# Packing rows of SBUF in a recommendation tower: transfers on SP's queue in place of copies

### What is the reference?

```python
def _cin_layer(x_prev, x0, W, b):
    return jnp.einsum('bik,bjk,hij->bhk', x_prev, x0, W) + b[None, :, None]
x1 = _cin_layer(inputs, inputs, W1, b1)
x2 = _cin_layer(x1, inputs, W2, b2)
res = jnp.concatenate([x1, x2], axis=1)
return jnp.sum(res, axis=-1)
...
e = jnp.stack([tbl_0[ids[:, 0]], tbl_1[ids[:, 1]], ..., tbl_25[ids[:, 25]]], axis=1)
z = _L0_rec_ref(e, L0_rec_W1, L0_rec_b1, L0_rec_W2, L0_rec_b2)
h = jnp.concatenate([z, dense_ctx], axis=1)
h = jnp.maximum(h @ W_top1 + b_top1, 0.0)
h = jnp.maximum(h @ W_top2 + b_top2, 0.0)
y = h @ W_top3
```

### Which lines change?

`pack` runs on SP's queue. Each copy between two places of `T`, or from `T` to `across`, becomes a transfer from SBUF to SBUF: 7 for chunk 0 and 12 for chunk 1 of each block. ScalarE and VectorE no longer pack. The transfers of a chunk count on a semaphore of that chunk, those aside (four to `across`, one to a column of `T`) on another. SP sends the result of block b-1 between the two chunks of block b.

```diff
-        def pack(engine, copy, b, c):
+        def pack(queue, b, c):
             own_l, cross_l = HALF * c, HALF * (1 - c)
-            engine.wait_ge(s_T, NG * b + GROUPS * (c + 1))
+            queue.wait_ge(s_T, NG * b + GROUPS * (c + 1))
             if c == 1:
                 alone = T[1][ALONE:ALONE + HALF, HALF:NF, :]
                 for q in range(QUARTERS):
-                    copy(across[q * ROWS:q * ROWS + HALF, :, :], alone[:, q * N_CROSS:(q + 1) * N_CROSS, :])
-                copy(T[0][ALONE:ALONE + HALF, NF, :], alone[:, HALF - 1, :]).then_inc(s_packed, 1)
-            copy(T[c][ALONE:ALONE + tri(SHORT), cross_l:cross_l + SHORT, :],
-                 T[c][0:tri(SHORT), own_l:own_l + SHORT, :]).then_inc(s_packed, 1)
-            if c == 1:
-                engine.wait_ge(s_packed, PACKS * b + 3)
+                    queue.dma_start(across[q * ROWS:q * ROWS + HALF, :, :],
+                                    alone[:, q * N_CROSS:(q + 1) * N_CROSS, :]).then_inc(s_aside, 16)
+                queue.dma_start(T[0][ALONE:ALONE + HALF, NF, :], alone[:, HALF - 1, :]).then_inc(s_aside, 16)
+            queue.dma_start(T[c][ALONE:ALONE + tri(SHORT), cross_l:cross_l + SHORT, :],
+                            T[c][0:tri(SHORT), own_l:own_l + SHORT, :]).then_inc(s_moved[c], 16)
             for l, first, end, slot, row in MOVES:
-                last = copy(T[c][row:row + end - first, l_of(c, slot), :], T[c][first:end, own_l + l, :])
-            last.then_inc(s_packed, 1)
+                if c == 1 and slot < N_OWN:
+                    queue.wait_ge(s_aside, ASIDE * (b + 1))
+                queue.dma_start(T[c][row:row + end - first, l_of(c, slot), :],
+                                T[c][first:end, own_l + l, :]).then_inc(s_moved[c], 16)
...
+            for b in range(BLOCKS):
+                pack(sp, b, 0)
+                if b > 0:
+                    send(b - 1)
+                pack(sp, b, 1)
+            send(BLOCKS - 1)
...
-                pe.wait_ge(s_packed, PACKS * b + 2)
+                pe.wait_ge(s_moved[0], MOVED * (b + 1))
                 add_z2(0, MOVE)
...
-                pe.wait_ge(s_packed, PACKS * b + 3)
+                pe.wait_ge(s_aside, ASIDE * (b + 1))
...
-                pe.wait_ge(s_packed, PACKS * (b + 1))
+                pe.wait_ge(s_moved[1], MOVED * (b + 1))
                 add_z2(1, MOVE, last=True).then_inc(s_z2_ps, 1)
```

More of the change, by code:

```diff
@@ L57, in dlrm_tower @@
              (8, 0, tri(9), 0, 64)]
-    PACKS = 5
+    MOVED = 16 * (1 + len(MOVES))
+    ASIDE = 16 * (QUARTERS + 1)
     PER_CHUNK = N_OWN + HALF
@@ L158, in dlrm_tower @@
         s_fold = sem("s_fold")
-        s_packed = sem("s_packed")
+        s_moved = [sem(f"s_moved{c}") for c in range(NCH)]
+        s_aside = sem("s_aside")
         s_w12t = sem("s_w12t")
@@ L217, in _, with send @@
             sp.dma_start(top[:, :], top_in).then_inc(s_top, 16)
-            for b in range(BLOCKS):
+            def send(b):
                 sp.wait_ge(s_y, b + 1)
                 sp.dma_start(out[b * P:(b + 1) * P, :].rearrange("p o -> o p"), y[:, :]).then_inc(s_out, 16)
+            for b in range(BLOCKS):
[4 more added lines that the diff above has]
+            send(BLOCKS - 1)
             sp.wait_ge(s_out, 16 * BLOCKS)
@@ L316, in _ @@
                     keep_w12(0)
-                    pack(act, nc.scalar.copy, 0, 0)
                 else:
@@ L324, in _ @@
                     keep_w12(1)
-                    pack(act, nc.scalar.copy, 0, 1)
                     act.wait_ge(s_kb2, 1)
@@ L545, in _ @@
                             multiply(b, 2 * (f - LAG) + 1)
[L546 to L549, removed]
                     if f == HALF:
@@ L555, in _ @@
                 multiply(b, NF - 1)
-            pack(dve, nc.vector.tensor_copy, BLOCKS - 1, 0)
-            pack(dve, nc.vector.tensor_copy, BLOCKS - 1, 1)
         @block.tensor
```

### What does the profiler show before the change?

One profiled execution on the slowest core, in us unless ns is written; L12 is line 12 of the kernel. 1 busy time (PEld: TensorE's weight loads), 2 busy tenths in 40 slices (PEclk: granted clock), 3 DMA queues, 4 the chain that ended last, 5 costly groups with the idle time before them and its releaser, 6 DMA issues.

```text
span 170.3 us, 3041 instructions
## 1 busy us (share of the span) xinstructions
PE 136.1 (80%) x1068; PEld 124.1 (73%) x1068; DVE 98.2 (58%) x515; ACT 102.3 (60%) x200; POOL 104.8 (62%) x110
## 2 busy tenths in 40 slices
PE   0299980004998979999999997699979399999995
PEld 0156640004987969998999996699979299999993
DVE  5125799899799615471199935625996463216100
ACT  0977778521479899848668566376381656662022
POOL 4778787777777777777777777777777740000000
PEclk9999998555699985899999999999999759999999
DMA  2996100001110110001111110100010100000000
GB/s 16 361 369 204 18 12 12 12 15 15 18 12 12 15 16 14 14 13 15 15 12 15 13 14 12 15 15 14 15 15 12 14 12 4 0 0 4 0 0 0
DMA packets 5115, 5.80 MB, mean 34 GB/s; under 512 B 2118, under 2 KB 3914, under 8 KB 4972
## 3 DMA queue, kind: packets, MB, share of 16 engines
q0 software_dynamic: 3328, 1.71, 7.3%
q1 hardware_dynamic: 1196, 2.75, 5.0%
q10 hardware_dynamic: 576, 1.15, 1.8%
HBM read 5.60 MB, written 0.00 MB: 33 GB/s over the span
## 4 chain that ended last, share of the span: by engine, by line
POOL 56%; PE 19%; issue 18%; DMA 2%; ACT 2%; POOLq 1%; DVE 0%
POOL emb L236 56%; PE ring L577 7%; PE z_ps L594 4%; PE z_ps L644 3%; PE h_ps L635 3%; DMA emb<-in_tbl,idx 1%; ACT diag L260 1%; DMA idx<-in_ids 1%; POOLq L83 1%; PE h_ps L626 1%; PE z_ps L652 1%; PE z_ps L611 0%; ACT h L296 0%; ACT z L285 0%; ACT y L303 0%
## 5 line engine op out<-in xcount | busy, mean ns | idle before, releaser
L236 POOL DMA_INDIRECT emb<-in_tbl,idx x104 | 104.1, 1001 | 32.8 <-issue 31.4
L577 PE MATMUL ring<-diag,pairs 128*96 128x108 f32 (+1 forms) x512 | 52.6, 266 | 19.3 <-DVE diag L369 15.6
L577 PEld LDWEIGHTS ring<-diag,pairs 128*96 128x96 f32 (+1 forms) x512 | 51.2, 176 | 21.0 <-issue 19.5
L360 DVE STREAM_TRANSPOSE embT<-emb 128x32 f32<-128x32 f32 x104 | 24.6, 238 | 39.8 <-DMA emb<-in_tbl,idx 39.5
L277 ACT COPY room_t<-ring 96x432 f32<-96x432 f32 (+1 forms) x64 | 32.6, 518 | 22.2 <-PE ring L577 22.2
L260 ACT COPY diag<-embT 32x416 f32<-32x416 f32 (+2 forms) x48 | 31.5, 657 | 14.0 <-DVE embT L360 13.5
L377 DVE TENSOR_TENSOR pairs<-embT 128x32 f32<-128x32 f32 (+12 forms) x104 | 37.0, 372 | 2.9 <-PE ring L577 2.6
L594 PE MATMUL z_ps<-room_t,w 124*128 124x128 f32 (+7 forms) x256 | 33.7, 294 | 0.1
L594 PEld LDWEIGHTS z_ps<-room_t,w 124*128 124x128 f32 (+7 forms) x256 | 32.4, 208 | 0.8 <-DVE room_t L203 0.3
L567 PE MATMUL ring<-w1f,room_t 128*128 128x352 f32 x52 | 17.6, 503 | 7.5 <-DVE w1f L517 7.5
L567 PEld LDWEIGHTS ring<-w1f,room_t 128*128 128x128 f32 x52 | 10.9, 211 | 13.7 <-DVE w1f L517 7.5
(11 more groups left out here) (53 smaller groups left out, 87.1 us busy)
## 6 DMA issues: line engine op xcount, KB each, us to landing
emb<-in_tbl,idx POOLq DMA_INDIRECT x104, 2.4
top<-in_top SPq DMA_DIRECT2D x1, 1026.5 KB, 12.2
room_t<-in_w SPq DMA_DIRECT2D x3, 256.0 KB, 5.0
room_t<-in_w ACTq DMA_DIRECT2D x3, 256.0 KB, 6.3
wz_nat<-in_wz SPq DMA_DIRECT2D x1, 640.0 KB, 7.9
w_nat<-in_w ACTq DMA_DIRECT2D x1, 352.0 KB, 4.3
room_t<-in_w SPq DMA_DIRECT2D x1, 128.0 KB
out_y<-y SPq DMA_DIRECT2D x4, 0.5 KB
```

What stands on the lines that cost most here:

```text
L236: nc.gpsimd.indirect_dma_start(emb[b % 2][:, f, :], None, tables[f], bass.IndirectOffsetOnAxis(ap=idx[:, b, f:f + 1], axis=0)).then_inc(s_ ...
L360: nc.vector.transpose(embT[b % 2][:, :, f], emb[b % 2][:, f, :]).then_inc(s_turned, 1)
L577: last = nc.tensor.matmul(ring[n % RING][0:ROWS_OF[c], i * WIDE:(i + 1) * WIDE], pairs[c][:, r, :], diag[:, r, :, :], start=True, stop=True)
```

### What were the times without the change?

| | |
|---|---|
| median of 3 runs | 171.74 us (169.98 to 171.96) |
| profiled execution | 172.11 us, span 170.3 us |
| POOL busy | 104.8 us (62%), 104 gathers of 1001 ns |
| PE busy | 136.1 us (80%) |
| DVE busy | 98.2 us (58%) |
| ACT busy | 102.3 us (60%) |
| chain that ended last | POOL 56%, PE 19%, issue 18%, DMA 2%, ACT 2% |
| PE idle before the product at 135.21 us | 2.88 us, for ACT's z |
| granted TensorE clock, 135.2 to 141.2 us | 0.51 |
| granted TensorE clock, 141.2 to 170.3 us | 1.00 |

### What did the forecast say?

GpSimd's gathers were taken to bound the kernel up to about 140 us, TensorE from block 3's sums on. Late packed rows added half a microsecond: 171.7 + 0.5 = 172.2 us, range 170.0 to 176.5.

### What happened to the run time?

Run time went up by 3.8%.

The kernel with the transfers takes 178.23 us as the median of 4 runs (177.02 to 180.71), against 171.56 us before (169.98 to 171.96): a ratio of 1.0383, 95% interval 1.0278 to 1.0489. The forecast was 172.2 us, 170.0 to 176.5. One of the four runs, 180.71 us, fell in a slower state of the chip, so the ratio is that of the other three, with a mean of 177.83 us, to the mean before, 171.26 us. The profiled execution took 177.02 us, its span 175.2 us against 170.3.

What follows compares the result with a forecast made beforehand.

Steps and rivals of the forecast that it cites:

- Where the change counts: Whole kernel: gathers set the end to about 140 us, then TensorE; freed copies gain almost nothing, only block 3's packing counts.
- The slack: Block 3, chunk 1: VectorE packs until 158.30 us, packed rows are first read at 160.80 us, 2.5 us to spare.
- The price of an issue: Block 3, chunk 1, SP's queue: 0.35 us per transfer, from issues that took 0.28 to 0.44 us.
- issued by 158.6 us, landed at 160.4 to 161.5: Block 3, chunk 1: six more transfers issued by 158.6 us, the last landing 0 to 0.7 us after 160.80.
- The rows that z1 reads: Block 3, chunk 1: five transfers aside, issued by 156.5, landed by about 158.0 us, before z1 reads at about 159.0.
- The landing: Transfers of block 3, chunk 1: 1.83 us from issue to awaited, taken from a small load.
- The clock: Block 3's end: after TensorE idles some 3 us, a granted clock of 0.51 costs some 4 us more.
- slower path: Block 3: transfers about 0.6 us each, chunk 1 near 164 us, 179 us; slower by over 2% given 0.23.

### Why was the prediction wrong?

The main cause of the loss: the last chunk of the last block needs 12 transfers, SP issues them one after the other at 0.54 to 0.9 us each (one took 1.59), and behind them nothing is left to hide the delay. The packed rows came 11.0 us after the last sums were in `T`, where TensorE needed them about 6.1 us after; TensorE waited 1.72 and 2.31 us, and its granted clock fell to 0.50. With only the packing of block 3 put back on VectorE, and all else left to transfers, the kernel took 171.99 us, which cannot be told from the kernel before (ratio 1.0048, interval 0.9997 to 1.0100).

**Where the change counts: right.** The forecast said that GpSimd's gathers hide everything before block 3's sums, that the copies taken off VectorE and ScalarE gain nothing there, and that TensorE sets the end after them. The stretch from the first sum of block 3 to the end grew from 29.1 to 35.7 us, the 6.7 us by which the medians differ, and was 29.1 us again with block 3 packed by copies. In all six profiles that sum starts 3.7 to 4.1 us after the last gather does, so it still follows the gathers. But the packing of block 2 is hidden by little: the copies by ScalarE that come after it ended 0.96 us before the sum started.

**The slack: right.** In the profile before, the packed rows of chunk 1 had to be there about 6.1 us after the sums (160.80 - 154.72). All the rest hung on when they would come.

**The price of an issue: wrong, and this is the step that failed.** The forecast priced the issues at 0.35 us each, from loads at the kernel's start, which read HBM; in that same timeline two other loads took 0.50 and 0.71 us, which it left out. The transfers of `pack` go from SBUF to SBUF, and an issue cost about twice the forecast's price: medians of 0.74 us for the 13-row transfers, 0.78 for the 28-row ones and 0.63 for the moves of single slots. In the run that issued transfers one by one on an idle queue, 13 rows of 384 elements took 0.91 us from SBUF and 0.32 us from HBM, 16 and 32 rows 0.59 and 0.55 against 0.32. So the eleven issues ahead of the last one took 8.9 us instead of 3.9 (11 x 0.35), 5.0 us more, 0.8 of it by the one issue of 1.59 us. The term "issued by 158.6 us, landed at 160.4 to 161.5" became 161.88 and 164.0, although the sums were there 1.7 us earlier. The rows that z1 reads, moved by the first five of these transfers and foreseen 3.3 us after the sums, were used 6.0 us after them, so z1 waited as well, which the forecast had ruled out.

The Trainium skill's page "DMA: Bandwidth & Descriptors", section "Issuing engines are not separate DMA queues", says that starting transfers from several engines saves only the sequencer's time to initiate them, usually small beside the transfer. The trace agrees with the first part, and not with "usually small" for this chain of small transfers: the issues in series took 8.9 us, the landing behind them 2.1. With the same rows issued from SP's and ScalarE's queues side by side the packed rows came 7.9 instead of 11.0 us after the sums, and the kernel took 174.30 instead of 178.23 us (ratios to the kernel before 1.0176 and 1.0383). The same page of the Trainium skill, in "Why a DMA increments its semaphore by 16 and not by 1", says that the issuing sequencer itself writes the part of the 16 counts for which the transfer uses no DMA engine. The trace does not show that this is what the odd row counts cost: from SBUF 16, 32 and 128 rows took 0.54 to 0.59 us, 2 and 4 rows 0.63 to 0.64, 13 and 28 rows 0.74 to 0.91 and 45 rows 0.88, but from HBM 4 and 13 rows took no longer (0.26 and 0.32) than 16 and 32 (0.32). Why a transfer between two places of SBUF is dearer to issue stays open.

**The landing: right.** The forecast took 1.8 us or somewhat more from an issue to its landing; the last transfer's rows were awaited 2.08 us from its issue.

**The clock: a second term, right in kind, held too unlikely and priced too high.** The forecast named it on its slower path, with issues of 0.6 us, rows near 164 us, an idle time of some 3 us and then a granted clock near 0.5 that costs some 4 us more, and put 179 us to it; the measured case was that path, which it had taken for the less likely. With useless products in TensorE's two waits, the rows landing nearly as late (10.65 us after the sums), the clock stayed at 1.00, the 26 records of the packed slots took 3.17 instead of 4.61 us, and the stretch from block 3's first sum to the end 34.0 instead of 35.7 us. So of 6.7 us about 1.4 is the clock in the profiled execution, and the other 5.3 the late rows. TensorE idled longer than that path said, 4.0 us in two waits, and the clock cost less, so that its 179 us lies so near the measured 178.23 is in part luck.

### What carries over to other kernels?

A transfer's issue is work on a queue like any other: count the issues in series between the last producer and the first consumer, and price each from an issue of the same kind, with the same source, destination and rows, not from any load at hand. Here twelve copies that took VectorE 3.6 us in all, in a tail where it idles, were cheaper than twelve issues of 0.5 to 0.9 us with a landing behind them. What was moved off engines that set no end gained nothing, and the last pass of the loop, which nothing follows, is where the delay showed.

### What did the runs show that was not expected?

- On SP's idle queue the issue of a transfer into the same tile took 0.26 to 0.32 us from HBM and 0.55 to 0.91 us from SBUF, for the same rows and bytes. Stores of one row from SBUF to HBM took 0.25 to 0.42 us, so SBUF as a source is not dear by itself.
- TensorE's clock fell after an idle time of 1.72 us in block 3 of the changed kernel (0.50 from 160.2 us), and not after 1.38 and 2.37 us in block 2 of the same execution (1.00 from 126.5 to 139.4 us), nor after 1.53 us in block 3 with two queues. Nor is its price steady: in the kernel with single transfers added at its start, run once, whose tail is the same, the 26 records of the packed slots took 5.92 us at 0.50, after waits of 1.34 and 2.91 us. What it was that told these apart stays open.
- The third of the four transfers to `across` in block 3 took 1.59, 1.35, 1.23 and 1.24 us to issue in the four kernels that have it, and the four 3.14 us together, 0.74 to 0.78 each, in blocks 1 and 2 of the changed kernel. What held it was not tried.
- Between executions block 3's first sum moved with the gathers, from 139.46 to 141.76 us where the last gather started at 135.62 and 137.97 us, so two profiles are better compared from that point on than from their starts.
